# Moving the placement of TensorE's operands in SBUF by fractions of 512 bytes

**Trace summary.** How to read it: one execution, slowest core, us unless ns; L and a number is a source line. 1 busy time by engine, 2 the same in 40 slices (tenths; PEclk the granted TensorE clock), 3 DMA queues, 4 the chain that set the end, 5 groups by cost and what they waited for, 6 DMA issues and landing times.

```text
span 778.8 us, 11674 instructions
## 1 busy us (share of the span) xinstructions
PE 748.0 (96%) x3296; PEld 617.7 (79%) x3296; DVE 626.7 (80%) x1134; ACT 599.5 (77%) x1032; POOL 237.1 (30%) x721
## 2 busy tenths in 40 slices
PE   2979999999999999999999999999999999999995
PEld 1768888888888888888888888888888888888873
DVE  4778888888888888888888888888888888888663
ACT  3648878777887887788788778878877887787774
POOL 4242223333222333332233333223333322233000
PEclk9999999999999999999999999999999999999998
DMA  9403554444455444445544444554444455533311
GB/s 220 96 27 82 135 136 112 106 108 109 109 135 136 119 99 110 110 107 135 136 121 97 113 110 104 136 136 123 94 115 104 108 134 136 128 90 90 85 28 41
DMA packets 199599, 86.04 MB, mean 110 GB/s; under 512 B 142432, under 2 KB 191216, under 8 KB 199536
## 3 DMA queue, kind: packets, MB, share of 16 engines
q1 hardware_dynamic: 197616, 84.77, 44.8%
q10 hardware_dynamic: 1920, 0.54, 0.4%
HBM read 52.77 MB, written 32.51 MB: 110 GB/s over the span
## 4 chain that ended last, share of the span: by engine, by line
PE 94%; issue 2%; DVE 2%; POOL 1%; ACT 1%; DVEq 0%; SPq 0%; ACTq 0%
PE bank L918 30%; PE bank L925 29%; PE bank L856 23%; PE bank L919 7%; PE bank L891 1%; PE bank L900 1%; PE bank L890 1%; PE bank L901 1%; PE bank L975 0%; PE bank L870 0%; DVE xn L637 0%; DVE s_row_inv L810 0%; DVE sign L755 0%; DVE stats L617 0%; ACT r_buf L505 0%
## 5 line engine op out<-in xcount | busy, mean ns | idle before, releaser
L505 ACT ACTIVATE r_buf<-bank,s 128x512 f32<-128x512 f32 x256 | 174.7, 683 | 110.4 <-PE bank L919 109.6
L700 DVE TENSOR_TENSOR q_l<-q_buf,q_h 128x512 fp32r<-128x512 f32 x256 | 174.1, 690 | 70.0 <-ACT q_h L514 66.8
L925 PE MATMUL bank<-q_h,tern 128*128 128x512 f32 x512 | 199.3, 389 | 1.0 <-DVE q_l L700 1.0
L918 PE MATMUL bank<-xT_h,tern 128*128 128x512 f32 x512 | 199.4, 389 | 0.4 <-ACT low_st L562 0.4
L925 PE MATMUL bank<-q_l,tern 128*128 128x512 f32 x512 | 199.2, 389 | 0.0
L918 PE MATMUL bank<-xT_l,tern 128*128 128x512 f32 x512 | 199.2, 389 | 0.0
L511 ACT ACTIVATE q_buf<-r_buf 128x512 f32<-128x512 f32 x256 | 162.1, 633 | 8.1
L410 POOL TENSOR_TENSOR mean<-stats 128x4 f32<-128x4 f32 x32 | 7.0, 220 | 416.2 <-DVE stats L617 409.8
L925 PEld LDWEIGHTS bank<-q_h,tern 128*128 128x128 f32 x512 | 96.1, 188 | 21.4 <-DVE q_l L700 1.4
L918 PEld LDWEIGHTS bank<-xT_h,tern 128*128 128x128 f32 x512 | 96.1, 188 | 20.7 <-ACT low_st L562 0.8
L918 PEld LDWEIGHTS bank<-xT_l,tern 128*128 128x128 f32 x512 | 96.1, 188 | 19.9
(11 more groups left out here) (141 smaller groups left out, 1194.1 us busy)
## 6 DMA issues: line engine op xcount, KB each, us to landing
xbuf<-L_attn_x SPq DMA_DIRECT2D x128, 128.0 KB, 4.1
xres<-L_attn_x SPq DMA_DIRECT2D x128, 128.0 KB, 2.8
out<-obuf SPq DMA_DIRECT2D x124, 128.0 KB, 2.3
turned<-xblk SPq DMA_DIRECT2D x120, 128.0 KB, 2.5
xT<-turned SPq DMA_DIRECT2D x30, 512.0 KB, 4.4
wfc_nat<-L_ffn_w_fc SPq DMA_DIRECT2D x1, 1024.0 KB, 10.1
wpj_nat<-L_ffn_w_proj SPq DMA_DIRECT2D x4, 256.0 KB, 9.6
wu_nat<-L_attn_W_U SPq DMA_DIRECT2D x1, 512.0 KB, 6.8
```

Of the source, the lines that this page charges most:

```text
L505: act.activation(r_buf[:, h % 2, :], p_bank[h % 2][:, :], ACT.Relu, scale=s1[:, h:h + 1]).then_inc(r_done, 1)
L700: dve.tensor_tensor(q_l[:, h % QR, :], q_buf[:, h % QR, :], q_h[:, h % QR, :], ALU.subtract).then_inc(ql_done, 1)
L918: pe.matmul(dst, tern1[:, kd, cols], m[:, k % 2, kd, :], start=(kd == 0 and m is xT_h), stop=False)
L925: ins = pe.matmul(y_bank[g][:, :], tern2[:, h, g * P:(g + 1) * P], m[:, h % QR, :], start=False, stop=(h == H - 1 and m is q_l))
```

**Starting point.**

| | before |
|---|---|
| median of three runs | 781.64 us |
| the profiled execution's own time | 780.86 us |
| its span in the profile | 778.8 us |
| TensorE matmuls busy (PE) | 748.0 us, 96% |
| TensorE weight loads busy (PEld) | 617.7 us, 79% |
| VectorE busy (DVE) | 626.7 us, 80% |
| ScalarE busy (ACT) | 599.5 us, 77% |
| GpSimd busy (POOL) | 237.1 us, 30% |
| granted TensorE clock, mean | 0.995 of full speed |

**Computes.**

```python
def attn(x, ...):
    pre = x @ W_toP
    U = einsum('btd,dpa->btpa', x, W_U)
    Fg = sigmoid(x @ W_F)
    t = (U * W_V).sum(-1) + pre
    lam = sigmoid(Fg @ W_lam)
    u_in = t @ B_mat
    s[n] = lam[n] * s[n - 1] + u_in[n]        # along time
    return (t + s @ C_mat) @ W_fromP

def bitlinear(x, w):
    scale = clip(mean(abs(w), axis=1), 1e-5)
    tern = clip(round(w / scale), -1, 1)
    return x @ (tern * scale).T

def ffn(x, ...):
    h = bitlinear(x, w_fc) + gate * (x @ v.T @ fast_b.T @ u.T)   # 1024 wide
    r = max(h, 0)
    return bitlinear(r * r, w_proj)

xn = layernorm(x)
out = x + attn(xn) + ffn(xn)
```

**Patch.** Every SBUF tensor is still declared in the same order. `tern1`, the first stationary array, now starts at a multiple of 512 bytes, where it had started 256 bytes behind one; the other stationary arrays follow it without a gap, in sizes that are multiples of 512. `spare`, ahead of the streamed arrays, is placed at a multiple of 512 and has 192 bytes of each partition in place of 1056, so the streamed arrays start 192 bytes behind a multiple of 512, where they had started at one. The arrays between move by 256 bytes against that grid too. No instruction is added, removed or reordered.

```diff
-        def sb(name, shape, dt=F32):
-            return ctx.enter_context(nc.sbuf_tensor(name, shape, dt))
+        def sb(name, shape, dt=F32, align=32):
+            return ctx.enter_context(nc.sbuf_tensor(name, shape, dt, align_bytes=align))
...
-        tern1 = sb("tern1", [P, KD, HID], F32R)
+        tern1 = sb("tern1", [P, KD, HID], F32R, 512)
         tern2 = sb("tern2", [P, H, D], F32R)
         low_st = sb("low_st", [P, HID], F32R)
...
         xT = sb("xT", [P, KD, TOK])
-        spare = sb("spare", [P, 264])
+        spare = sb("spare", [P, 48], F32, 512)
         xT_h = sb("xT_h", [P, 2, KD, TOK], F32R)
         xT_l = sb("xT_l", [P, 2, KD, TOK], F32R)
```

**Estimate beforehand.** The prediction took TensorE to bound the kernel. Saving 3 ns on each of 3200 matmuls, 10 us off 781.6 us, gave 772 us, with a range of 742 to 786 us.

**After the run.** Slower: a run takes 2.7% more time than it did.

The kernel became slower: 802.83 us (median of four runs, 800.5 to 803.91) beside 781.51 us before in the same comparison, a ratio of 1.0267 with a 95% interval of 1.0249 to 1.0285. That is 21.3 us more. The instructions of every engine and their order are the same.

What follows compares the result with a forecast made beforehand.

Steps and rivals of the forecast that it cites:

- TensorE bounds the kernel and only its pace can move the end: Whole kernel: TensorE busy 748.0 of 778.8 us, never pausing mid-run, so only a change of its pace counts.
- The 13.5 ns: TensorE's 512-column matmuls: about 32 cycles lost with each beyond 213.3 ns, 43 us over 3200, perhaps from SBUF reads meeting.
- a quarter of the loss: TensorE's 3200 matmuls: the new distance was estimated to save 3 ns each, 10 us; chance of faster 0.50.
- A fixed cost, nothing moves: Rival for TensorE's matmuls: the 32 cycles are a fixed cost of four-byte weight loads; time stays 781.6 us; chance 0.33.
- The strongest way to slower: Rival for TensorE's matmuls: more reads meet at the new distance, 4.5 ns each, adding 14 us to 796 us; chance 0.17.

**Why the prediction was wrong.**

The main cause is the distance between the streamed arrays' start and the stationary arrays' start, taken modulo 256 bytes. It was 0 before (the stationary arrays stood 256 bytes behind a multiple of 512, the streamed ones at one) and is 192 after (0 and 192 bytes behind one). At 192 the starts of matmuls, each with its weight load, lie 233.3 ns apart in place of 226.7, at the same granted clock. Moving the stationary arrays alone by 64 bytes, to the distance of after with every streamed array at its address of before, made the kernel take 802.05 us beside 780.36. Putting both kinds at the same place, 192 bytes behind a multiple of 512, with the streamed arrays as after the change, made it take 779.98 us beside 780.49 (one run each).

- *TensorE bounds the kernel and only its pace can move the end.* Right. 3200 matmuls times 6.67 ns is 21.3 us, the measured loss; the costliest operations of VectorE and ScalarE kept their lengths within 3 ns (690 to 691 and 683 to 686), and their waits for TensorE grew with it.
- *The 13.5 ns that each matmul takes beyond its 512 columns, counted at one column a cycle of 2.4 GHz, depend on where streamed and stationary arrays lie against each other.* Right that the distance moves the pace; that all of the 13.5 ns come from it wasn't shown. At a distance of 0 or 256 bytes modulo 512 they are still 13.3 ns, in four placements.
- *At the new distance a quarter of the loss goes, 3 ns a matmul, 10 us in all.* This step failed, in sign. The loss grew by half, from 13.3 to 20.0 ns. The trace of before had one distance only, 256 bytes modulo 512, and the prediction said so; it then took 256 for a distance with something left to win. The runs show 0 and 256 at 226.67 ns and every other distance that was tried above it: before already stood on the best pace seen. The even starts, 227, 227 and 226 ns apart, spoke neither for nor against a collision that could be cured: every placement at the best pace was even, but so were two of the slow ones. The quarter had no row behind it.
- *A fixed cost, nothing moves.* Wrong for the change; it stays possible for the 13.3 ns that no placement took away.
- *The strongest way to slower: the loss grows by a third, 4.5 ns each, to 796 us.* The mechanism that came true, sized too small: 6.67 ns and 802.8 us. With 0.17 it had the smallest chance of the three, though nothing in the rows told the sign.
- *The range of 742 to 786 us.* It left 4 us above the time before and 40 below it, though the same mechanism worked both ways. With no row at a second distance, a range with equal room on both sides was all that the trace bore out.

The Trainium skill says, on its page "SBUF — State Buffer" (section "SBUF: two separate sides"), that within the engines only the port pair of VectorE and GpSimd brings contention and that PE never waits on anyone, and on "TensorE: Matmul & The Clock Gate" (section "Step-by-step: what each phase is for") that the streamed operand and the weight loads have two independent read ports. By that rule moving arrays would change nothing; the runs don't agree, as moving the weights alone by 64 bytes cost 21.7 us. The measurement decides.

What stays open is what happens inside: that the weight load, which runs beside the stream, is the other party is argued from this, that in the middle of the run nothing else reads the stationary arrays; no run took the weight loads away. Nor do the runs explain why the gaps alternate in two slow placements of distance 192 and are even in the two others, both with stationary arrays at 256.

**What to carry to other kernels.**

Where TensorE is busy without a pause, read its pace from the starts of its matmuls and compare it with the pace of another placement at the same granted clock: here the pace changed with instructions and clock unchanged, the operands' placement was the cause, and no chain of waits showed it. In fp32r matmuls of 512 columns with a weight load each, keep the streamed arrays a multiple of 256 bytes from the weights, and hold such a placement by alignment, since a small array added between them moves it unseen: 64 bytes cost 2.7% here. When a trace has only one value of the quantity that a change moves, it can suggest the mechanism but tells neither its size nor its sign, and the range has to be open both ways.

**What the runs showed of the hardware that was not expected.**

- The pace depends on the distance between streamed and stationary arrays and not, as far as its mean shows, on the place of either: 226.7 ns with both at 0, with both at 192, and with the stationary and streamed arrays at 256 and 0 or at 0 and 256; 233.33 ns at distances 192 and 448 in four placements; 232.4 ns at 128.
- The extra time has a beat that spans matmuls: 231 and 236 ns in turn after the change, a row such as 232, 241, 233, 230, 232, 228, 230, 233, 241 with the distance 128. With several distances in one kernel a matmul's gap depended on those before it, between 225 and 241 ns.
- Even at the best distance a matmul of 512 columns in fp32r, with a weight load each, takes 226.7 ns at the full clock. The Trainium skill gives 215.7 ns for 512 columns back to back on "TensorE: Matmul & The Clock Gate" (section "Wait — 56ns, not 53.3ns?"). No run here shows that figure, and none tells whether the 11 ns between the two are the weight loads', the type's or the placement's.
